# One attention-and-experts kernel: TensorE's loop reordered, pair 1 laid out ahead of the fifth weight load and rounded on POOL, the rotation table spread by a matmul, the masks shared

## The chip, the cores and the metric

The kernel runs on the 8 cores of one Trainium2 chip. Each core takes 4 of the 32 batches and computes them alone; all cores run the same program on their own data, with the weights and tables given to each. A core has five engines that run side by side: TensorE (PE, matmuls into PSUM), VectorE (DVE), ScalarE (ACT), POOL (GpSimd) and SyncE (SP, which only issues DMAs here). The metric is device time in microseconds of the slowest core. Before the change the median of 3 runs is 106.58 us (106.29 to 106.66).

## The reference

Per core x and the context are 4 batches of 64 channels by 256 positions. Everything is float32.

```python
# attention: 8 heads of 8 channels, rotary positions on q and k
xn = layernorm(x)                                   # over the 256 positions
q, k, v = Wq @ xn + bq, Wk @ c + bk, Wv @ c + bv    # 64x64 weights, c is the context
q, k = rotary(q), rotary(k)
p = softmax(q k^T / sqrt(8)); out = p v
x = x + tanh(g_xattn) * (Wo @ out + bo)
# 8 experts with 176 hidden units, the best two of each row
xn = layernorm(x); scores = xn @ Wg.T; w = softmax over the top 2
y = sum_e w[e] * (silu(xn @ W1[e].T) * (xn @ W2[e].T)) @ W3[e].T
x = x + tanh(g_ffn) * y
```

## The kernel before

**Tiling.** Two batches of 64 channels fill 128 partitions: a "pair". There are 2 pairs. The 16 head-and-batch combinations of a pair are worked in 4 groups of 4, so there are 8 groups; 0 to 3 belong to pair 0, 4 to 7 to pair 1. To keep float32 accuracy at TensorE's faster float32r type, queries and keys are split in rounded and remainder parts (three terms, held in `kq`). A small DMA per group (`lay`, L212) moves 96 partitions of them into the query tile `qS` and the key tile `kS`; the keys are then spread with masks into `kM`, one copy per head of the group. For groups 0 and 1 the engines do the masks (ScalarE and VectorE two each for group 0, POOL four for group 1); for the others DMAs do (`mask_groups`, L218), four per two groups. `kM` holds 4 groups, so the masks of groups 4 and 5 may only be written once group 1's transposed scores are done, those of 6 and 7 once group 3's are.

**A group's work.** `score(n, i)` (L333) computes scores of two heads, VectorE reduces them to row maxima (`row_max`, L753), TensorE turns these (`turn_max`, L358), ScalarE copies them as one more row of the query tile (`copy_max`, L598), `score_t(n, h)` (L366) computes the transposed scores of a head with the maximum subtracted, ScalarE takes the exponential (`expo`, L604), and `weigh(n, s)` (L375) multiplies with the values into `pv_bank`. `normalise` on VectorE divides after every second group, in four steps. Scores alternate between two banks (`s_bank`), transposed scores too (`st_bank`).

**The opening.** Layer norm of pair 0, projections on TensorE, rotation of pair 0 on VectorE (`rotate`, L707) with the table `tab`, rounding on ScalarE. Pair 1's projections are copied out by ScalarE (`copy_rope`), rotated on POOL (`rotate`, L937), rounded by ScalarE (`round_qk`, between the exponentials of groups 0 and 1), and the remainder is again POOL's. `warm` (L305) multiplies zeros, which keeps TensorE busy.

**The experts.** Eight up-weight and four down-weight pieces of 352 KB are loaded by SyncE into four staging buffers (`w_raw`); POOL splits each in a rounded and a remainder part (L959, L961, and L966, L968). A load from the fifth on waits for a split (`load_up`, L239). The FFN then runs on TensorE (`up`, `turn_h`, `down`).

**What sets the order.** Every engine's instruction list is written by hand and runs in order; semaphores link them. SyncE's list is one row too: a wait in it holds up all DMAs behind it, the fifth weight load being one of them:

```python
for i in range(RAW + 1):
    load_up(i)                 # L273: the fifth waits for up_split 1
...
for n in range(GPP, GROUPS):   # L281: pair 1 is laid out
    lay(sp, n, 0)
    lay(sp, n, 1)
```

## Time and profile before

| what | value |
|---|---|
| median of 3 runs | 106.58 us |
| profiled execution, device time | 106.65 us |
| span of its slowest core (core 7) | 104.9 us, mean granted clock 0.870 |
| other cores | 102.1 to 104.0 us, clocks 0.883 to 0.914 |
| busy: TensorE, VectorE, POOL, ScalarE | 77.3, 56.8, 45.3, 38.6 us (74, 54, 43, 37%) |
| DMA over the span | 8.08 MB; the rotation table 258.5 KB, 5.4 us to landing |
| an up-weight load, issue to landing | 4.7 us |
| a lay of keys, issue to landing | 2.5 us |

The profile is of one execution, on its slowest core. Times in it are microseconds from the first instruction of that core. A matmul row "x4" of 256 columns in float32r is four matmuls; an f32 matmul counts as two. "issue" is time in which the engine waited for nothing that the profile shows; here it mostly means a semaphore that several DMAs fill.

### The profile page before, as it was taken

Reading aid. Unit: us, or ns where it says so; the run is one execution under the profiler, and the core shown is the slowest. Engines: PE = TensorE matmul, PEld = TensorE weight load, DVE = VectorE, ACT = ScalarE, POOL = GpSimd, SP = SyncE. Lnnn points to the kernel's source line nnn. Section 1 sums busy time; section 2 is a strip of 40 time slices with the busy share of each in tenths; the row PEclk is TensorE's granted clock in tenths of the full one; section 3 lists DMA queues with packets and bytes.
Section 4 is the critical chain, followed back from the end, with each engine's and each line's share of the span. In section 5 each row is a group of like instructions: output and inputs, shape, how many; then the busy total and the mean of one; then the engine's idle time right before and its main releaser. Section 6 shows DMA issues by size and latency. Waiting matters only on the chain.

```text
span 104.9 us, 1526 instructions; the slowest of 8 cores (102.1 to 104.9 us)
## 1 busy us (share of the span) xinstructions
PE 77.3 (74%) x514; PEld 58.1 (55%) x514; DVE 56.8 (54%) x121; ACT 38.6 (37%) x80; POOL 45.3 (43%) x57
## 2 busy tenths in 40 slices
PE   5689286976962000089984799889999999999990
PEld 2167054874631000049551486445887989999990
DVE  4549671858440000044990348683499988858721
ACT  3264363167674000003645046766321433205210
POOL 7602396005569999709980053039800560000000
PEclk9999965599999555555699679999999999999999
DMA  1970561497000574295002691000000000000101
GB/s 35 222 209 2 129 172 38 83 323 185 6 0 0 156 189 114 57 235 176 0 15 62 172 322 63 3 0 0 6 0 0 0 0 0 0 6 0 50 0 50
DMA packets 6119, 8.08 MB, mean 77 GB/s; under 512 B 1056, under 2 KB 4448, under 8 KB 6112
## 3 DMA queue, kind: packets, MB, share of 16 engines
q1 hardware_dynamic: 5712, 7.63, 27.5%
q10 hardware_dynamic: 400, 0.36, 1.1%
q8 instruction: 4, 0.07, 0.2%
q14 instruction: 3, 0.02, 0.1%
HBM read 5.56 MB, written 0.26 MB: 56 GB/s over the span
## 4 chain that ended last, share of the span: by engine, by line
PE 51%; issue 13%; DVE 12%; DMA 10%; ACT 5%; POOL 4%; SPq 2%; DVEq 0%; POOLq 0%; ACTq 0%
PE st_bank L371 11%; PE s_bank L350 9%; PE s_bank L410 9%; PE pv_bank L386 8%; DMA tab<-in_table_a_dram 5%; DMA qS<-kq 5%; PE pv_bank L457 4%; PE aux L457 4%; ACT probs L604 2%; PE st_bank L447 2%; DVE h L842 2%; PE st_bank L308 2%; POOL wup_lo L961 2%; PE aux L314 2%; DVE rot_b L829 1%
## 5 line engine op out<-in xcount | busy, mean ns | idle before, releaser
L753 DVE TENSOR_REDUCE mpl<-s_bank 128x4 fp32r<-128x1024 f32 x16 | 19.5, 1226 | 30.0 <-PE s_bank L350 29.7
L604 ACT ACTIVATE probs<-st_bank 128x512 f32<-128x512 f32 x32 | 18.2, 598 | 31.0 <-PE st_bank L371 30.9
L350 PE MATMUL s_bank<-kM,qS 128*128 128x256 f32 x64 | 14.1, 353 | 18.0 <-issue 15.9
L350 PEld LDWEIGHTS s_bank<-kM,qS 128*128 128x128 f32 x64 | 11.5, 242 | 20.3 <-issue 17.5
L371 PE MATMUL st_bank<-qS,kM 128*128 128x256 f32 x64 | 14.7, 337 | 3.3 <-ACT qS L598 2.8
L371 PEld LDWEIGHTS st_bank<-qS,kM 128*128 128x128 f32 x64 | 10.1, 208 | 11.2 <-issue 6.9
L961 POOL TENSOR_TENSOR wup_lo<-w_raw,wup_hi 128x704 fp32r<-128x704 f32 (+1 forms) x8 | 13.5, 1684 | 0.7
L386 PE MATMUL pv_bank<-probs,vE 128*32 128x256 f32 x128 | 11.3, 436 | 0.5 <-ACT probs L604 0.5
L410 PE MATMUL s_bank<-wup_hi,xT_hi 128*128 128x352 f32 (+1 forms) x32 | 8.3, 342 | 0.4 <-DVE xT_lo L795 0.4
L410 PE MATMUL s_bank<-wup_hi,xT_lo 128*128 128x352 f32 (+1 forms) x32 | 7.7, 323 | 0.0
L410 PE MATMUL s_bank<-wup_lo,xT_hi 128*128 128x352 f32 (+1 forms) x32 | 7.7, 323 | 0.0
L959 POOL TENSOR_SCALAR wup_hi<-w_raw 128x704 fp32r<-128x704 f32 (+1 forms) x8 | 6.3, 784 | 3.0 <-DMA w_raw<-in_w_up_dram 3.0
L933 POOL TENSOR_SCALAR veps<-mv 128x1 f32<-128x1 f32 x4 | 0.9, 225 | 14.8 <-DVE mv L785 12.2
L968 POOL TENSOR_TENSOR wdn_lo<-w_raw,wdn_hi 128x704 fp32r<-128x704 f32 x4 | 6.8, 1702 | 0.3
L623 ACT ACTIVATE rot_a<-s_bank 128x352 f32<-128x352 f32 x8 | 3.7, 466 | 8.7 <-PE s_bank L410 8.7
L966 POOL TENSOR_SCALAR wdn_hi<-w_raw 128x704 fp32r<-128x704 f32 x4 | 3.1, 779 | 6.9 <-DMA w_raw<-in_w_down_dram 6.8
L842 DVE SCALAR_TENSOR_TENSOR h<-s_bank,wrow,rot_b 128x176 f32<-128x176 f32 x16 | 5.6, 394 | 0.8
L630 ACT ACTIVATE hT_hi<-st_bank 128x512 fp32r<-128x512 f32 (+1 forms) x6 | 3.4, 564 | 7.0 <-PE st_bank L447 6.9
L410 PEld LDWEIGHTS s_bank<-wup_hi,xT_hi 128*128 128x128 f32 x32 | 5.2, 189 | 1.4 <-issue 0.8
L308 PE MATMUL s_bank<-zeros_b 128*128 128x512 bf16 x14 | 4.8, 492 | 1.2 <-DVE zeros_b L857 1.2
L410 PEld LDWEIGHTS s_bank<-wup_hi,xT_lo 128*128 128x128 f32 x32 | 5.6, 188 | 0.0
L410 PEld LDWEIGHTS s_bank<-wup_lo,xT_hi 128*128 128x128 f32 x32 | 5.6, 188 | 0.0
(109 smaller groups left out, 128.7 us busy)
## 6 DMA issues: line engine op xcount, KB each, us to landing
w_raw<-in_w_up_dram SPq DMA_DIRECT2D x6, 352.0 KB, 4.7
w_raw<-in_w_down_dram SPq DMA_DIRECT2D x4, 352.0 KB, 5.4
kS<-kq SPq DMA_DIRECT2D x8, 96.0 KB, 2.5
w_raw<-in_w_up_dram SPq DMA_DIRECT2D x2, 356.0 KB, 3.9
qS<-kq SPq DMA_DIRECT2D x7, 96.0 KB, 2.3
kM<-kS SPq DMA_DIRECT2D x12, 48.0 KB
tab<-in_table_a_dram SPq DMA_DIRECT2D x1, 258.5 KB, 5.4
xt<-in_x_dram SPq DMA_DIRECT2D x2, 128.0 KB, 4.1
```

What stands on the lines that cost most here:

```text
L308: pe.matmul(to, zeros_b[:, 0:P], zeros_b[:], start=True, stop=True)
L350: mm = pe.matmul(s_bank[i][:, h, t * T:(t + 1) * T], qS[:, n, t * P:(t + 1) * P], kM[:, n % GPP, HP * i + h, :], start=True, stop=True)
L371: mm = pe.matmul(st_bank[h % 2][:, s * T:(s + 1) * T], kM[:, n % GPP, h, s * P:(s + 1) * P], qS[:, n, :], start=True, stop=True)
L386: mm = pe.matmul(pv_bank[Q * j:Q * j + Q, 0:T], vE[:, p, s, g * GH + j, :], probs[:, n % 2, j, s, :], start=first, stop=last_one)
L410: mm = pe.matmul(to, a[i](k), b[j](k), start=(first and n == 0 and k == 0), stop=(last and n == 2 and k == KD - 1))
L457: mm = pe.matmul(y_bank[p][:, 0:T], a[:, j % HBUF, i * P:(i + 1) * P], w[:, b0 + i, :], start=(b0 + i == 0 and m == 0), stop=(b0 + i == FC ...
L604: nc.scalar.activation(probs[:, n % 2, h, :, :].rearrange("p s t -> p (s t)"), st_bank[h % 2][:], ACT.Exp, scale=SCALE).then_inc(exp_done, 1)
L753: nc.vector.tensor_reduce(mpl[:, n % 2, :, at:at + HP].rearrange("p t h -> p h t"), s_bank[i][:].rearrange("p h (t s) -> p h t s", t=TC), ...
L842: last = nc.vector.scalar_tensor_tensor(h[:, p, e * HID:(e + 1) * HID], v_bank[m % 2][:, v0 + i * HID:v0 + (i + 1) * HID], wrow[:, p, e:e ...
L959: nc.gpsimd.tensor_scalar(up_piece(wup_hi, i), load_raw(i), 1.0, 0.0, ALU.mult, ALU.add).then_inc(up_rounded, 1)
L961: nc.gpsimd.tensor_tensor(up_piece(wup_lo, i), load_raw(i), up_piece(wup_hi, i).bitcast(F32), ALU.subtract).then_inc(up_split, 1)
L968: nc.gpsimd.tensor_tensor(dn_piece(wdn_lo, i), load_raw(UP_LOADS + i), dn_piece(wdn_hi, i).bitcast(F32), ALU.subtract).then_inc(dn_split, 1)
```

## The change

- **Rotation table.** It came as 128 partitions, a pattern of 8 repeated 16 times, with the biases behind it. It now comes as 8 partitions with a 0/1 matrix; one f32 matmul spreads it into PSUM, and ScalarE copies it to `turns`. The biases come with the projection weights.
- **Opening of TensorE.** 5 warming matmuls ahead instead of 7, 10 instead of 6 before the first score, and none behind it; pair 1's keys are projected ahead of the values; group 0's second score step stands ahead of pair 1's query projection.
- **TensorE's loop.** A round starts with the turned maximum of group n, and its transposed scores come in two pairs, with the weighing of group n-1 between.
- **Masks.** Group 1: ScalarE two, POOL two (POOL had four). The four mask DMAs of groups 2 and 3: two by SyncE, two by ScalarE.
- **Pair 1.** POOL rounds it (three steps for key and query each) instead of ScalarE. SyncE lays its keys, then its masks, then its queries, and only then the fifth weight load.
- **VectorE's normalise steps** stand at other places between the maxima.

```diff
     f = np.arange(T, dtype=np.float32)[:, None] * inv.astype(np.float32)[None, :]
     f = np.concatenate([f, f], axis=-1)
     sign = np.where(np.arange(KCH) < KCH // 2, -1.0, 1.0).astype(np.float32)
-    cos = np.tile(np.cos(f).T, (P // KCH, 1))
-    sin = np.tile((np.sin(f) * sign).T, (P // KCH, 1))
-    return np.concatenate([cos, sin], axis=1).astype(np.float32)
+    spread = np.tile(np.eye(KCH), (1, P // KCH))
+    return np.concatenate([np.cos(f).T, (np.sin(f) * sign).T, spread], axis=1).astype(np.float32)
...
-        cosT, sinT = tab[:, A_COS:A_COS + T], tab[:, A_SIN:A_SIN + T]
-        bias = [tab[:, A_BIAS + i:A_BIAS + i + 1] for i in range(5)]
+        tab = sb("tab", [KCH, A_ALL])
+        turns = sb("turns", [P, 2 * T])
+        cosT, sinT = turns[:, A_COS:A_COS + T], turns[:, A_SIN:A_SIN + T]
...
-        WARM_START, WARM_Q, WARM_LAY, WARM_FIRST = 7, 1, 6, 2
+        WARM_START, WARM_Q, WARM_LAY = 5, 1, 10
         GATE = 12
+        ROPE = 6
...
             sp.dma_start(xt[:, 0, :], x_d[0]).then_inc(x_in[0], 16)
+            sp.dma_start(tab[:], table_a).then_inc(tab_in, 16)
             sp.dma_start(wp[:, 0:2 * P + COLS], w_proj[:, 0:2 * P + COLS]).then_inc(wp_in[0], 16)
-            sp.dma_start(tab[:], table_a).then_inc(tab_in, 16)
             sp.dma_start(xt[:, 1, :], x_d[1]).then_inc(x_in[1], 16)
...
             sp.wait_ge(rope[0], 8)
             lay(sp, 1, 1)
-            for n in range(2, GPP):
-                lay(sp, n, 0)
-                lay(sp, n, 1)
+            for i in range(2):
+                for n in range(2, GPP):
+                    lay(sp, n, i)
             sp.wait_ge(k_laid[2], 16)
             sp.wait_ge(k_laid[3], 16)
             sp.wait_ge(k_filled, GPP - 2)
-            for j in range(GH):
+            for j in range(HP):
                 mask_groups(sp, j, 2, GPP, k_in[0])
-            for i in range(RAW + 1):
+            for i in range(RAW):
                 load_up(i)
             sp.wait_ge(k_in[0], 16 * GH)
-            sp.wait_ge(act_masked, HP)
+            sp.wait_ge(act_masked, 2 * HP)
             sp.wait_ge(dve_masked, HP)
-            sp.wait_ge(pool_masked, GH)
-            sp.wait_ge(rounded[1], 4)
-            sp.wait_ge(rope[1], 8)
+            sp.wait_ge(pool_masked, HP)
+            sp.wait_ge(rope[1], ROPE)
             for n in range(GPP, GROUPS):
                 lay(sp, n, 0)
-                lay(sp, n, 1)
             sp.wait_ge(k_laid[GPP], 16)
             sp.wait_ge(k_laid[GPP + 1], 16)
             sp.wait_ge(scored_t, 4 * HALF)
             for j in range(GH):
                 mask_groups(sp, j, 0, HALF, k_in[1])
-            for i in range(RAW + 1, UP_LOADS):
-                load_up(i)
+            sp.wait_ge(rope[1], 2 * ROPE)
+            for n in range(GPP, GROUPS):
+                lay(sp, n, 1)
+            load_up(RAW)
+            load_up(RAW + 1)
+            load_up(RAW + 2)
             sp.wait_ge(k_laid[GPP + 2], 16)
             sp.wait_ge(k_laid[GPP + 3], 16)
             sp.wait_ge(scored_t, 4 * GPP)
             for j in range(GH):
                 mask_groups(sp, j, HALF, GPP, k_in[2])
+            load_up(RAW + 3)
...
                 elif n == 1:
-                    pe.wait_ge(pool_masked, HP * (i + 1))
+                    if i == 0:
+                        pe.wait_ge(act_masked, 2 * HP)
+                    else:
+                        pe.wait_ge(pool_masked, HP)
...
             warm(WARM_START, s_bank[0][:, 0, :])
+            pe.wait_ge(tab_in, 16)
+            pe.matmul(aux[:], tab[:, A_SPREAD:A_SPREAD + P], tab[:, 0:2 * T], start=True, stop=True).then_inc(tab_spread, 1)
...
             pe.wait_ge(wp_in[2], 16)
+            project_k(1, s_bank[1][:, 0, :])
             for p in range(PAIRS):
                 project_v(p)
-            project_k(1, s_bank[1][:, 0, :])
...
             warm(WARM_LAY, s_bank[0][:, 0, :])
             score(0, 0)
+            pe.wait_ge(gates_ready, 1)
+            pe.wait_ge(rope_copied, 2)
+            score(0, 1)
             for r in range(2):
                 project_q(1, aux, r)
-            pe.wait_ge(gates_ready, 1)
             pe.wait_ge(rope_copied, 4)
-            score(0, 1)
-            warm(WARM_FIRST, st_bank[0][:])
             score(1, 0)
-            turn_max(0)
-            warm(WARM_FIRST, st_bank[0][:])
-            score(1, 1)
-            score_t(0, 0)
-            score_t(0, 1)
-            score_t(0, 2)
-            score(2, 0)
-            score_t(0, 3)
-            turn_max(1)
             last = GROUPS - 1
-            for n in range(2, last + 1):
-                score(n, 1)
-                score_t(n - 1, 0)
-                score_t(n - 1, 1)
-                weigh(n - 2, 0)
-                if n == last:
+            for n in range(last):
+                turn_max(n)
+                score(n + 1, 1)
+                if n:
+                    weigh(n - 1, 0)
+                score_t(n, 0)
+                score_t(n, 1)
+                if n + 2 <= last:
+                    score(n + 2, 0)
+                if n:
+                    weigh(n - 1, 1)
+                score_t(n, 2)
+                score_t(n, 3)
+                if n == last - 1:
                     project_out(0)
-                score_t(n - 1, 2)
-                if n < last:
-                    score(n + 1, 0)
-                weigh(n - 2, 1)
-                score_t(n - 1, 3)
-                turn_max(n)
-
-
+
+
+            turn_max(last)
             weigh(last - 1, 0)
             score_t(last, 0)
...
+            act.wait_ge(tab_spread, 1)
+            nc.scalar.activation(turns[:], aux[:], ACT.Identity).then_inc(tab_copied, 1)
...
             nc.scalar.activation(tg[:], gts[:], ACT.Tanh).then_inc(tanh_g, 1)
-            mask_k(0)
-            mask_k(2)
             copy_rope(0)
+            mask_k(0, 0)
+            mask_k(0, 2)
+            mask_k(1, 0)
+            mask_k(1, 1)
+            act.wait_ge(k_laid[2], 16)
+            act.wait_ge(k_laid[3], 16)
+            act.wait_ge(k_filled, GPP - 2)
+            for j in range(HP, GH):
+                mask_groups(act, j, 2, GPP, k_in[0])
+            copy_rope(1)
+            copy_max(0)
+            expo(0, 0)
+            expo(0, 1)
             for p in range(PAIRS):
                 copy_v(p)
-            copy_rope(1)
-            copy_max(0)
-            for h in range(GH):
-                expo(0, h)
-            round_qk(1, 0)
+            expo(0, 2)
+            expo(0, 3)
             last = GROUPS - 1
                 copy_max(n)
                 for h in range(GH):
                     expo(n, h)
-                if n == 1:
-                    round_qk(1, 1)
...
-            dve.wait_ge(tab_in, 16)
+            dve.wait_ge(tab_copied, 1)
+            dve.wait_ge(wp_in[0], 16)
...
             for n in range(GROUPS):
-                r = n // SLOTS - 2
+                r = (n - 3) // SLOTS
                 row_max(n, 0)
-                if r >= 0 and n % SLOTS == 0:
-                    normalise(r, 0)
-                if r >= 0 and n % SLOTS == 1:
+                if n >= 4 and n % SLOTS == 0:
+                    normalise(r, 1)
+                    normalise(r, 2)
                     normalise(r, 3)
                 row_max(n, 1)
-                if r >= 0 and n % SLOTS == 0:
-                    normalise(r, 1)
-                    normalise(r, 2)
+                if n >= 3 and n % SLOTS == 1:
+                    normalise(r, 0)
...
+            def round_qk(i):
+                at = ROPE * i
+                pool.wait_ge(rope[1], at + 3)
+                nc.gpsimd.tensor_scalar(kq[:, 1, i, 0, :], rot_a[:, 1, i, :], 1.0, 0.0, ALU.mult, ALU.add).then_inc(rope[1], 1)
+                nc.gpsimd.tensor_scalar(kq[:, 1, i, 2 - i, :], rot_a[:, 1, i, :], 1.0, 0.0, ALU.mult, ALU.add).then_inc(rope[1], 1)
+                pool.wait_ge(rope[1], at + 5)
                 nc.gpsimd.tensor_tensor(kq[:, 1, i, 1 + i, :], rot_a[:, 1, i, :], kq[:, 1, i, 0, :].bitcast(F32),
                                         ALU.subtract).then_inc(rope[1], 1)
...
-            pool.wait_ge(tab_in, 16)
+            pool.wait_ge(tab_copied, 1)
             inverse_root(1, ln1, root1, mv, veps, rstd)
+            rotate(0)
             pool.wait_ge(wp_in[0], 16)
             pool.wait_ge(ks_zeroed, 1)
             pool.wait_ge(k_laid[1], 16)
-            for j in range(GH):
+            for j in range(HP, GH):
                 nc.gpsimd.tensor_scalar(kM[:, 1, j, :], kS[:, 1, :].bitcast(F32), mask_at[:, j:j + 1], one_at[:, j:j + 1],
                                         ALU.mult, ALU.add).then_inc(pool_masked, 1)
-            rotate(0)
-            remainder(0)
+            round_qk(0)
             rotate(1)
-            remainder(1)
+            round_qk(1)
```

The main loop of TensorE, one round in the old order (aux takes the turned maximum, L350 scores, L371 transposed scores, L386 weighs):

```order
L362 MATMUL aux<-ident_r,mpl 128x128 x2
L350 MATMUL s_bank<-kM,qS 128x256 x4
L371 MATMUL st_bank<-qS,kM 128x256 x4
L386 MATMUL pv_bank<-probs,vE 32x256 x4
L371 MATMUL st_bank<-qS,kM 128x256 x2
L350 MATMUL s_bank<-kM,qS 128x256 x4
L386 MATMUL pv_bank<-probs,vE 32x256 x4
L371 MATMUL st_bank<-qS,kM 128x256 x2
```

and one round in the new order, where the same calls have the lines L370, L358, L379 and L394:

```order
L370 MATMUL aux<-ident_r,mpl 128x128 x2
L358 MATMUL s_bank<-kM,qS 128x256 x4
L394 MATMUL pv_bank<-probs,vE 32x256 x4
L379 MATMUL st_bank<-qS,kM 128x256 x4
L358 MATMUL s_bank<-kM,qS 128x256 x4
L394 MATMUL pv_bank<-probs,vE 32x256 x4
L379 MATMUL st_bank<-qS,kM 128x256 x4
```

The first weighing has moved ahead of the first two transposed scores, and the last two transposed scores stand together at the end.

SyncE's list from the masks of groups 2 and 3 on, old order (L220 masks, L242 up loads, L216 lays):

```order
L220 DMA kM<-kS 24x2x256 x4
L242 DMA w_raw<-in_w_up_dram 128x712 x2
L242 DMA w_raw<-in_w_up_dram 128x704 x3
L216 DMA kS<-kq 96x1x256
L216 DMA qS<-kq 96x1x256
L216 DMA kS<-kq 96x1x256
L216 DMA qS<-kq 96x1x256
L216 DMA kS<-kq 96x1x256
L216 DMA qS<-kq 96x1x256
L216 DMA kS<-kq 96x1x256
L216 DMA qS<-kq 96x1x256
L220 DMA kM<-kS 24x2x256 x4
```

and the new order, down to the masks of groups 6 and 7 and the last up load (L222 masks, L244 up loads, L218 lays):

```order
L222 DMA kM<-kS 24x2x256 x2
L244 DMA w_raw<-in_w_up_dram 128x712 x2
L244 DMA w_raw<-in_w_up_dram 128x704 x2
L218 DMA kS<-kq 96x1x256 x4
L222 DMA kM<-kS 24x2x256 x4
L218 DMA qS<-kq 96x1x256 x4
L244 DMA w_raw<-in_w_up_dram 128x704 x3
L222 DMA kM<-kS 24x2x256 x4
L244 DMA w_raw<-in_w_up_dram 128x704
```

One load of 704 columns has moved from ahead of the lays to behind them, and the four key lays, the masks and the four query lays follow each other in this order.

## Rows read from the trace of the kernel before

**Rows 1.** The page: granted clock in 40 slices of 2.62 us, three groups of instructions.

```profile
PEclk9999965599999555555699679999999999999999
...
L753 DVE TENSOR_REDUCE mpl<-s_bank 128x4 fp32r<-128x1024 f32 x16 | 19.5, 1226 | 30.0 <-PE s_bank L350 29.7
L604 ACT ACTIVATE probs<-st_bank 128x512 f32<-128x512 f32 x32 | 18.2, 598 | 31.0 <-PE st_bank L371 30.9
...
L961 POOL TENSOR_TENSOR wup_lo<-w_raw,wup_hi 128x704 fp32r<-128x704 f32 (+1 forms) x8 | 13.5, 1684 | 0.7
```

**Rows 2.** Chain that ended last, in order of time: start us, us, what.

```profile
1.62 5.43 DMA tab<-in_table_a_dram
...
16.81 1.19 PE s_bank L350 x4
...
34.02 0.33 SPq L242
...
35.30 2.77 DMA qS<-kq
38.07 6.82 issue
44.89 1.19 PE s_bank L350 x4
...
56.15 2.06 issue
58.21 1.00 PE s_bank L350 x4
...
62.12 0.66 PE st_bank L371 x4
...
63.80 0.47 PE s_bank L350 x4
...
66.37 0.74 PE st_bank L371 x4
...
73.56 1.26 PE s_bank L410 x6
```

**Rows 3.** Waits of all engines and of SyncE: total us, times, longest.

```profile
PE s_bank L350 <- issue: 15.9, 3, 12.8
...
SPq L242 <- POOL wup_lo L961: 13.1, 1, 13.1
```

**Rows 4.** Timeline, 5 to 19 us: start us, us, engine, line, operation, idle before.

```profile
5.09 1.13 PE L314 MATMUL st_bank<-ct,wp 128*128 128x256 f32 x4 [0.93 <-DMA wp<-in_w_proj_dram]
...
13.42 0.74 PE L350 MATMUL s_bank<-kM,qS 128*128 128x256 f32 x4 [2.16 <-DMA qS<-kq]
...
15.34 0.72 POOL L941 TENSOR_TENSOR rot_a<-rot_a,tab 128x256 f32<-128x256 f32 x1
...
18.94 15.40 SPq L242 DMA_DIRECT2D w_raw<-in_w_up_dram  x5
```

**Rows 5.** Timeline, 28 to 54 us: TensorE, POOL and SyncE.

```profile
28.09 0.50 PE L371 MATMUL st_bank<-qS,kM 128*128 128x256 f32 x2
...
30.50 0.93 POOL L955 TENSOR_SCALAR xres<-xt,tgo 128x256 f32<-128x256 f32 x2
...
53.38 3.29 SPq L220 DMA_DIRECT2D kM<-kS  x4
```

**Rows 6.** Busy time by stretch (us, PE, PEld, DVE, ACT, POOL), granted clock, DMA share, GB/s.

```profile
19.00:26.00 7.00, 5.46 (x34) 4.61 (x33) 5.08 (x5) 3.75 (x9) 1.26 (x2) 0.86 0.77 215
51.00:52.00 1.00, 1.00 (x9) 0.92 (x6) 1.00 (x1) 0.14 (x1) 1.00 (x1) 0.69 0.00 0
```

**Rows 7.** Timeline of VectorE's normalising product, 50 to 64 us.

```profile
50.56 1.65 DVE L769 TENSOR_TENSOR oT<-oT,rden 128x128 f32<-128x128 f32 x1
...
63.58 0.50 DVE L769 TENSOR_TENSOR oT<-oT,rden 128x128 f32<-128x128 f32 x1
```

53 lines of the change are left out of this document (24 added, 29 removed).

## The prediction

> **What bounds the kernel now.** I read the granted clock and busy shares of all cores first, then the chain of waits in order of time, then SyncE's own waits, then the timeline of two stretches. The profiled execution took 106.65 us, its slowest core's span 104.9 us; 1.75 us lie around the span. The median of the runs shown is 106.58 us, so the sum below, made against 106.65, needs no correction that matters.
>
> The chain [rows 2] shows where TensorE stands still: its longest idle time is 12.8 us and ends at 44.89 [rows 2, 3], so it has run out of pair 0 at 32.1. Then pair 1 has to be laid out. SyncE issues its DMAs in the order of the code, and ahead of pair 1 stands the fifth weight load, which needs a staging buffer that POOL frees only with its first split. That wait is 13.1 us long on SyncE's queue [rows 3]: the load goes out at 34.02, the lays follow, the query of group 4 lands at 38.07, and another 6.82 us pass as "issue" until TensorE starts at 44.89 [rows 2]. Those 6.82 us are the rest of the lays and four mask DMAs of 0.8 us each, all queued on SyncE. A second, smaller stop of 2.06 us stands at 56.15 for the masks of groups 6 and 7 [rows 2]. After each stop the clock is at its lower level for a time. In the row of granted clock, 40 slices of 2.62 us, it stands below 9 tenths in the slices of 13.1 to 21.0 us, 34.1 to 52.4 and 57.7 to 62.9 [rows 1]; after the long stop it comes back within 51 to 52 us [rows 6]. From 73.56 us, the first gated-FFN matmul, to the end of the span are 31.3 us in which nothing that the diff touches takes part.
>
> I therefore follow five moments: the first score (13.42), the end of group 1's transposed scores (28.09 + 0.50 = 28.6), the first score of group 4 (44.89), that of group 6 (58.21), and the FFN's start (73.56) [rows 2, 4, 5].
>
> **First score: 13.42 to about 12.7.** VectorE's rotation began at 7.08 because the rotation table landed at 7.05, 5.43 us after its issue [rows 2]. The table is now 8 partitions of 640 columns (20 KB), second in SyncE's row, and TensorE spreads it. Below, the landing can't beat the shortest sort in the trace, above it can't be worse than now; I take 2.5 to 3 us like the small lays (2.77 for a 96-partition one [rows 2]), landing by 4.0. The spreading matmul is an f32 one with 512 columns; 2 x 256 columns of two projections take 1.13 us [rows 4], so about 1.0, and ScalarE's copy of 128x512 costs an activation of 598 ns [rows 1]: ready by 5.6 to 5.7. The new limit is the key projection, which needs the projection weights (they came at 5.09 and are now third instead of second, one issue slot of 0.43 us later, but without 258 KB behind them) and ended at 6.22 [rows 4]. So the rotation starts at 6.3 to 6.5 instead of 7.08. I take 0.7 earlier; the bounds are 0 and 0.9. The masks of group 0 and the ten warming matmuls fit inside this time, and ScalarE, which now copies pair 1's key before it masks, has its first mask at 12.5, just before the query lands at 12.7.
>
> **End of group 1's transposed scores: 28.6 to about 24.5.** Three edits act here. (1) The second half of group 0's scores no longer waits for the query projection of pair 1 and ScalarE's copy of it: it follows the first half at 13.5 instead of at 16.81 [rows 2]. (2) The four warming batches of the old order, two pairs of which stand on the chain, are gone. (3) ScalarE now issues two of the four mask DMAs of groups 2 and 3, so they go out in two queues from about 14.2, for 1.7 us each, where one queue took 3.29 us for such four [rows 5]. What is late next: the score of group 1 waits for ScalarE's copies of pair 1's query, and ScalarE has the two extra masks (0.5 us each, an estimate from the 598 ns of an activation of twice the columns) and two DMA issues (1.7) in front, so it is done at 16.7; the first maximum is turned at 17.5. Then two rounds. In the first, ScalarE has its value copies (0.8 us) between the exponentials, so I count 2.5 us; the second 4.3: 17.5 + 2.5 + 4.3 = 24.3, and 24.5 with the small waits. Bounds: 23.5, and 27 if the clock falls there as it did in the slice from 13.1.
>
> **Group 4's first score: 44.89 to about 30.4.** POOL does pair 1's rotation before its two masks of group 1 (it had four), and rounds itself. Its chain: first product at 11.7 (it was 15.34 [rows 4]), three operations of 0.72, two masks and two roundings of 0.5 to 0.6 (the nearest row is 0.93 for two such tensor-scalar steps [rows 5]) and a subtraction of 0.72: keys ready at 16.9; three operations, two roundings, one subtraction more: queries at 20.9. The rounding costs POOL 4 x 0.5 us and takes four activations and two waits from ScalarE. POOL's residual pieces end at about 21.9 instead of 30.50 + 0.93 [rows 5], so each weight split comes some 9 us sooner. SyncE issues the key lays from about 17.7 to 20.2. They stand behind four weight loads, issued from 16 us where they were issued from 18.94 [rows 4]; in 19 to 26 us the DMA moved 215 GB/s [rows 6], 1.4 MB in 5 to 6.5 us, so the keys land by 22.5 to 23. The masks of groups 4 and 5 overwrite what group 1 still reads, so they wait for the 24.5. From that event to the next score the old trace has one clean case: SyncE waited for the end of group 3's transposed scores, the four mask DMAs run 3.29 us from 53.38 [rows 5], and the score starts at 58.21 [rows 2]: 4.8, or 4.9 us with the wait's own lag. Here the query lay of group 4 is queued behind the masks: 24.5 + 3.4 + 2.5 for its landing = 30.4. TensorE runs out at about 26.8, so a stop of 3.6 us stays where 12.8 were. Bounds: 29 and 33.
>
> The Trainium skill, "DMA: Bandwidth & Descriptors", section "Two DMAs through the same engine are not ordered", says that descriptors of one ring start in order though they overlap. By it the key lays would start only when the weight loads ahead have been started, which is what the 22.5 to 23 already assumes from the moved bytes; it speaks against putting four loads ahead of the keys, and the second rival is what it costs if they drain later.
>
> **Group 6's first score: 58.21 to about 43.8.** After the stop the clock is low for 3.5 us (0.6 and 0.7 in two slices of 2.62 [rows 1]) to 6.5 (44.89 to within 51 to 52 [rows 2, 6]). A score step of 4 matmuls is 1.19 us then against 0.47 at the full level [rows 2]. Rest of the round at the low clock: 1.2 score, 1.0 weighing, 1.2 transposed scores: 33.8. The new round at full clock, from one turned maximum: 1.05 until ScalarE has finished the two exponentials of the group before (598 ns each [rows 1]), 0.6 weighing, 0.5 two transposed scores, 0.57 score, 0.6 weighing, 0.5 two more: 3.8 us. The old one was 66.37 - 62.12 = 4.3, with a score, a weighing and a transposed score between ScalarE's exponentials and the next maximum behind the last of them [rows 2]. VectorE needs 2 x 1226 ns for the maxima [rows 1] and 0.7 on average for normalising, 3.2, so it is close but not the bound. A round wholly at the low clock is some 7; I take 5.2 for this one: 39.0. Then again 4.9 for the masks: 43.8. Bounds: 42 and 47.
>
> The normalising product of VectorE took 1.65 us while POOL was subtracting, and 0.50 alone [rows 7]. In the new order it stands with two others between two maxima. The Trainium skill, "SBUF — State Buffer", section "Who interferes with whom", says that a VectorE instruction with two SBUF inputs contends with a POOL one that reads SBUF; by it POOL's earlier splits would slow this product. At 1.15 us a time it can happen in up to three rounds, and moves a round's end only where VectorE is last: bounds 0 and 2 us for the whole, I take 0.
>
> **FFN's start: 73.56 to about 58.9.** The old distance from 58.21 is 15.35. Two rounds save 0.5 each, and the last part gives some of that back, as its residual, statistics, root and transpose follow one another in the old way: 15.1. Weights: the last up load is issued after the second masks, about 42.3, lands 4.7 later and is split by 49.6 (1684 ns for the subtraction [rows 1] and about half of that for the rounding, 2.5), well before 58.9; the down pieces need two more splits by some 70. POOL is no bound. The tail keeps its 31.3 us: 58.9 + 31.3 = 90.2 of span, and with 1.75 **92.0 us**.
>
> **The rivals.**
> *The clock falls in the opening as well.* The stop from 15.3 to 16.7 is 1.4 us, and the warming batches are gone. For it: the slices from 13.1 us on, after an idle time of 2.16 us that ends with the first score [rows 1, 4]. Against: the ten warming matmuls remove exactly that stop. Price: the 7 us to 24.5 are over half TensorE work, +2.5, and the later moments follow: 94.5.
> *Keys land late.* If the four weight loads hold the ring until after 24.5, or the small lays take 3 us more, masks and query slip by as much: 95. For it, the order in the ring; against, 215 GB/s and 1.5 us of slack.
> *The stops are shorter.* If the low clock lasts only 3 us after group 4's stop and rounds come to 3.6: 1.5 + 1.0 + 0.5 less: 89.
> *The loop itself brings nothing, or VectorE bounds it* through the contended product and normalising: rounds of 4.5 to 5 us, five times: 97 or more.
> *Slower than before.* One mechanism: the clock, once down after group 6's stop, doesn't come back in the FFN. There TensorE is nearly continuously busy for 31.3 us and six up matmuls take 1.26 [rows 2]; at half the clock that adds some 28 us: 119. It decides once about 15 us of TensorE work more than now run at the lower level. Against: the clock came back after each of three stops here [rows 1].
>
> **How the numbers follow.** Forecast 0.60 (own range 90.2 to 94), clock in the opening 0.15, late keys 0.09, shorter stops 0.10, VectorE-bound loop 0.05, slower 0.01. The range 89.0 to 96.5 holds the forecast and most of its neighbours. About 0.3% (0.3 us) is what a measurement tells from no change; all cases but the last are far below: faster 0.98, within 0.3% 0.01, slower 0.01.
>
> **What would show it.** In the new profile: SyncE's 13.1 us wait gone; the first score near 12.7; the four mask DMAs near 24.5 and the score of group 4 near 30.4, released by the query's landing; score of group 6 near 43.8; FFN from 58.9; the stretch after it 31.3 us long. A keys landing after 24.5, a low clock in 15 to 24 us, or VectorE as the releaser of the turned maxima would each put the fault at its step; a TensorE stop of over 5 us before group 4 would make the sum wrong.

## The result: 97.2 us, faster, and outside the range

The changed kernel takes 97.22 us (median of 4, 96.68 to 97.77) against 106.44 us for the kernel before (median of 4, 105.60 to 106.66). The ratio is 0.913, with a 95% interval of 0.904 to 0.922. The forecast was 92.0 us with a range of 89.0 to 96.5: the sign is right, about 9 us were gained where 14.6 were forecast, and the time lies outside the range. The profiled execution took 96.78 us with a span of 95.0 us, so 1.78 us lie around the span, against 1.75 before. Medians here are of all runs; ratios and their intervals leave out runs in which the cores of one die show a lower granted clock and take longer.

The page of the changed kernel (slowest core, core 6; same slices and groups as [rows 1], slices now 2.38 us wide):

```profile
PE   5899995688883199981699989589999899999990
PEclk9999999999999655999555999999999999999999
...
L605 ACT ACTIVATE probs<-st_bank 128x512 f32<-128x512 f32 x32 | 17.4, 600 | 20.2 <-PE st_bank L379 20.2
L761 DVE TENSOR_REDUCE mpl<-s_bank 128x4 fp32r<-128x1024 f32 x16 | 19.2, 1215 | 5.4 <-PE s_bank L358 5.4
```

TensorE's long stop before group 4 has shrunk to two slices (3 and 1 tenths busy), and VectorE now waits 5.4 us for scores where it waited 29.7. Two dips of the granted clock remain, one after each stop for masks.

The chain that ended last (start us, us, what), pieces that answer to [rows 2]:

```profile
1.16 2.69 DMA tab<-in_table_a_dram
3.90 2.07 PE aux L473 x2
5.97 2.01 PE st_bank L319 x4
...
15.03 0.98 ACT kM L579 x2
16.02 1.62 ACTq L222
...
30.64 2.28 DMA qS<-kq
32.92 0.04 issue
32.96 1.22 PE s_bank L358 x4
...
43.15 2.70 issue
45.85 1.19 PE s_bank L358 x4
...
60.64 0.98 DVE xn L797
...
63.04 1.27 PE s_bank L418 x6
```

The same five moments that the prediction follows, from these rows, [rows 2, 4, 5] and the timeline:

| moment (start, us) | before, core 7 | forecast | after, core 6 | miss of the step itself |
|---|---|---|---|---|
| first score | 13.42 | 12.7 | 15.69 | +3.0 |
| end of group 1's transposed scores | 28.6 | 24.5 | 27.1 | -0.4 |
| group 4's first score | 44.89 | 30.4 | 32.96 | 0.0 |
| group 6's first score | 58.21 | 43.8 | 45.85 | -0.5 |
| FFN | 73.56 | 58.9 | 63.04 | +2.1 |
| end of the span | 104.9 | 90.2 | 95.0 | +0.7 |

The last column is the step's length against the forecast length. The steps sum to the 4.8 us of the span, but for rounding. Three are too short in the forecast (opening, last rounds, tail), and the middle, which held the main argument, came out within half a microsecond on this core.

SyncE's waits in the changed kernel, as in [rows 3]:

```profile
SPq L286 <- PE st_bank L379: 2.8, 1, 2.8
...
SPq L244 <- POOL wup_lo L972: 0.4, 2, 0.2
```

The fifth load's 13.1 us wait is down to 0.2 at most. On this core SyncE now waits 2.8 us for group 1's transposed scores, and the four mask DMAs follow them.

### The profile page after: what moved, and what is told of

It is laid out like the page before. It is cut to its first block, busy times and chain, and to the rows that moved or that the text cites. A ratio compares the mean times of both kernels' runs of the same rounds, so it can differ in the third digit from the quotient of the medians.

```text
span 95.0 us, 1527 instructions; the slowest of 8 cores (93.1 to 95.0 us)
## 1 busy us (share of the span) xinstructions
PE 78.6 (83%) x514; PEld 58.4 (61%) x514; DVE 58.0 (61%) x121; ACT 37.7 (40%) x79; POOL 46.0 (48%) x59
## 4 chain that ended last, share of the span: by engine, by line
PE 54%; DVE 15%; DMA 7%; issue 7%; ACT 6%; SPq 5%; ACTq 3%; POOL 1%; DVEq 0%
PE s_bank L418 9%; PE st_bank L379 9%; PE pv_bank L394 9%; PE s_bank L358 7%; PE pv_bank L465 4%; PE aux L465 4%; PE st_bank L319 4%; SPq L222 3%; ACT probs L605 3%; DMA tab<-in_table_a_dram 3%; ACTq L222 3%; DMA qS<-kq 2%; PE aux L473 2%; PE st_bank L455 2%; DVE h L850 2%
## 5 line engine op out<-in xcount | busy, mean ns | idle before, releaser
L605 ACT ACTIVATE probs<-st_bank 128x512 f32<-128x512 f32 x32 | 17.4, 600 | 20.2 <-PE st_bank L379 20.2
L761 DVE TENSOR_REDUCE mpl<-s_bank 128x4 fp32r<-128x1024 f32 x16 | 19.2, 1215 | 5.4 <-PE s_bank L358 5.4
L358 PE MATMUL s_bank<-kM,qS 128*128 128x256 f32 x64 | 13.0, 332 | 8.8 <-DMA qS<-kq 3.6
L358 PEld LDWEIGHTS s_bank<-kM,qS 128*128 128x128 f32 x64 | 10.3, 223 | 10.5 <-DMA qS<-kq 5.1
L379 PEld LDWEIGHTS st_bank<-qS,kM 128*128 128x128 f32 x64 | 9.6, 210 | 7.2 <-issue 5.0
L972 POOL TENSOR_TENSOR wup_lo<-w_raw,wup_hi 128x704 fp32r<-128x704 f32 (+1 forms) x8 | 13.6, 1705 | 0.7
L379 PE MATMUL st_bank<-qS,kM 128*128 128x256 f32 x64 | 13.1, 329 | 0.0
L394 PE MATMUL pv_bank<-probs,vE 128*32 128x256 f32 x128 | 11.7, 447 | 1.1 <-ACT probs L605 1.1
L770 DVE STREAM_TRANSPOSE oT<-pv_bank 128x256 f32<-128x256 f32 x4 | 1.8, 448 | 12.4 <-PE pv_bank L394 12.4
L313 PE MATMUL s_bank<-zeros_b 128*128 128x512 bf16 x16 | 5.3, 474 | 1.2 <-DVE zeros_b L865 1.2
```

The lines of the kernel that those rows point to most:

```text
L358: mm = pe.matmul(s_bank[i][:, h, t * T:(t + 1) * T], qS[:, n, t * P:(t + 1) * P], kM[:, n % GPP, HP * i + h, :], start=True, stop=True)
L379: mm = pe.matmul(st_bank[h % 2][:, s * T:(s + 1) * T], kM[:, n % GPP, h, s * P:(s + 1) * P], qS[:, n, :], start=True, stop=True)
L394: mm = pe.matmul(pv_bank[Q * j:Q * j + Q, 0:T], vE[:, p, s, g * GH + j, :], probs[:, n % 2, j, s, :], start=first, stop=last_one)
L605: nc.scalar.activation(probs[:, n % 2, h, :, :].rearrange("p s t -> p (s t)"), st_bank[h % 2][:], ACT.Exp, scale=SCALE).then_inc(exp_done, 1)
L761: nc.vector.tensor_reduce(mpl[:, n % 2, :, at:at + HP].rearrange("p t h -> p h t"), s_bank[i][:].rearrange("p h (t s) -> p h t s", t=TC), ...
L972: nc.gpsimd.tensor_tensor(up_piece(wup_lo, i), load_raw(i), up_piece(wup_hi, i).bitcast(F32), ALU.subtract).then_inc(up_split, 1)
```

## The experiments

Twelve kernels were run. Eleven of them were timed in further runs beside the kernel before, on the same chip; the kernel before had a median of 106.2 to 106.3 us in these three batches. The changed kernel itself was timed in an earlier batch, so it is compared with them through the ratios. Where one step is judged, it is read on all eight cores.

### Is the slow opening a matter of the warming batches?

In the changed kernel, the spreading matmul and the projections behind it run at half speed. Timeline of TensorE in the changed kernel, core 6:

```profile
1.18 2.31 PE L313 MATMUL s_bank<-zeros_b 128*128 128x512 bf16 x5 [1.18 <-DVE zeros_b L865]
...
3.90 2.07 PE L473 MATMUL aux<-tab 8*128 8x512 f32 x2 [0.40 <-DMA tab<-in_table_a_dram]
...
5.90 2.08 PE L319 MATMUL st_bank<-ct,wp 128*128 128x256 f32 x4
```

The key projection took 1.13 us in the trace of the kernel before [rows 4]; here it is 2.08. The granted-clock row of the page is no help here: the trace holds no record of the clock until it first rises, and the row prints that gap as full. The first record stands at 10.95 us on this core and at 8.96 to 10.46 on the others; on cores 5 and 7, which have it at 8.96 and 8.99, the query projection took 1.35 and 1.37 us instead of 1.91. In the kernel before it stands at 3.83 to 4.64 on four cores and at 8.56 to 10.09 on the other four.

First experiment:

```diff
-        WARM_START, WARM_Q, WARM_LAY = 5, 1, 10
+        WARM_START, WARM_Q, WARM_LAY = 7, 1, 10
```

> The changed kernel with 7 warming batches ahead of the spreading matmul instead of 5. Theory A (in the changed kernel TensorE enters the opening at the lower clock because its first busy stretch was cut from 3.0 to 2.3 us): the spreading matmul begins near 4.2 us and the key projection of pair 0 takes about 1.1 us instead of 2.08, the query projection 1.0 instead of 1.91, the first score comes at 13.5 to 14.3 us instead of 15.69, and the time falls by 1.2 to 2.2 us, to about 95 to 96 us. Rival B (an f32 matmul over 8 rows, or the projections behind it, are slow for another reason): the durations stay at 2.1, 2.1 and 1.9 us, the first score moves by at most 0.3 us, the time stays at 96.7 to 97.5 us.

Measured: 99.14 us (97.71 to 99.67), ratio 0.933 (0.923 to 0.943), against 0.913 (0.904 to 0.922) for the changed kernel. No gain, which is against theory A; that it is slower is likely and not shown, as the intervals all but touch and the lowest run lies inside the changed kernel's own range. Core by core: on two of eight cores the spreading matmul took 1.12 and 1.16 us, the key projection 1.13, and the first score came at 13.6 and 14.4 us. On the other six they took 2.07 and 2.08, and the first score came at 15.6 to 16.1. The slowest core was one of the six (97.8 us of span); its timeline shows a further wait, for the masks of groups 2 and 3, and half speed behind it:

```profile
23.58 0.83 PE L358 MATMUL s_bank<-kM,qS 128*128 128x256 f32 x4 [1.77 <-DMA kM<-kS]
24.21 1.05 PE L379 MATMUL st_bank<-qS,kM 128*128 128x256 f32 x4
```

Why that DMA came late on this core was not tested. The two cores with the early first score ended at 95.0 and 94.5 us, later than all of the others but the slowest (93.3 to 94.3). On both the clock fell again right behind the first score, from 14.63 to 18.04 and from 14.16 to 17.58 us, and on both it was low for 6.8 us around the end of each of the two stops. So two more batches quicken the opening of some cores, and that lead is gone by the end.

Second experiment, in the kernel before:

```diff
-        WARM_START, WARM_Q, WARM_LAY, WARM_FIRST = 7, 1, 6, 2
+        WARM_START, WARM_Q, WARM_LAY, WARM_FIRST = 5, 1, 6, 2
```

> The kernel before with 5 warming batches instead of 7, nothing else. Theory A: its key projection, 1.13 us before, takes about 2.0 us, the query projection 1.9 instead of 1.03, and the time grows by 0.5 to 1.5 us. Rival B: the projections keep 1.1 and 1.0 us, the time stays at 106.5 us.

Measured: 106.19 us, one run. The key projection took 2.07 or 2.08 us on all eight cores. In the kernel before with its 7 batches it took 1.13 or 1.14 on four cores (0, 3, 6 and 7) and 2.07 or 2.08 on four. So the projections' price expected by theory A is there. The expected growth of the time is not seen, though one run cannot exclude it. In the kernel before, the start does not decide the end either: its slowest core, 7, has its first score at 13.42 us, earlier than five of the others, and a low clock from 14.07 to 20.90.

Together, the key projection ran at the full level with 7 batches on 4 of 8 cores in the kernel before, on 1 of 8 in e3_before_lays_first below, which has the same opening, and on 2 of 8 in e1_warm7. With 5 batches it did so on none of the 88 cores of eleven traces. The trace from which I read 1.13 us was of one of the lucky cores.

### How much does the order on SyncE bring alone?

```diff
-            for i in range(RAW + 1):
+            for i in range(RAW):
                 load_up(i)
...
-            for i in range(RAW + 1, UP_LOADS):
+            for i in range(RAW, UP_LOADS):
                 load_up(i)
```

> The kernel before with one edit on SyncE: the fifth weight load stands behind pair 1's lays and the masks of groups 4 and 5; rounding stays on ScalarE, four masks of group 1 on POOL, the old loop. Theory A (the 13.1 us wait for the fifth load was what held pair 1): SyncE then waits for POOL's last subtraction at 30.4 us, group 4's query is laid at 31.1, its first score comes about 4 us earlier, at 40.5 to 41, and the time is 102 to 103.5 us, a third of the whole change's gain. Rival B (the order alone brings most of the gain): the time is below 100 us. Rival C (the lays wait for something else anyway): 105.5 us or more.

Measured: 102.77 us (102.22 to 102.97), beside 106.34 (104.66 to 106.78) for the kernel before: 3.6 us by the medians, 2.4 between the lowest runs, as theory A had it. The chain of its slowest core:

```profile
29.40 0.73 POOL kq L950
30.14 0.03 SPq L280
30.17 0.03 issue
30.20 0.67 SPq L216
30.87 0.05 issue
30.92 2.35 DMA qS<-kq
33.27 7.03 issue
40.31 1.19 PE s_bank L350 x4
```

With the load out of the way, SyncE waits for POOL's last subtraction of pair 1, which follows ScalarE's rounding; then come the same 7 us of lays and masks in one row. TensorE's stop is 8.5 to 8.8 us over the cores instead of 12.7 to 12.9. So the order of the fifth load alone gives about 40% of the change's gain by the medians, and a quarter by the lowest runs.

### And the rounding on POOL?

The changed kernel, with pair 1 rounded by ScalarE again:

```diff
             expo(0, 2)
             expo(0, 3)
+            round_1(0)
...
                 for h in range(GH):
                     expo(n, h)
+                if n == 1:
+                    round_1(1)
...
-                nc.gpsimd.tensor_scalar(kq[:, 1, i, 0, :], rot_a[:, 1, i, :], 1.0, 0.0, ALU.mult, ALU.add).then_inc(rope[1], 1)
-                nc.gpsimd.tensor_scalar(kq[:, 1, i, 2 - i, :], rot_a[:, 1, i, :], 1.0, 0.0, ALU.mult, ALU.add).then_inc(rope[1], 1)
-                pool.wait_ge(rope[1], at + 5)
+                pool.wait_ge(rounded1, 2 * i + 1)
```

> The changed kernel with pair 1 rounded on ScalarE as before the change, two activations behind group 0's exponentials and two behind group 1's, POOL only subtracting. Theory A (the rounding on POOL frees pair 1's keys from ScalarE's queue): the keys are laid from 25.5 us instead of 21.75, the masks of groups 4 and 5 follow at 28.5 to 29.5 instead of 27.2, ScalarE's next copy of a maximum is 0.7 us later, group 4's first score is 1 to 2 us later and the time 1 to 2.5 us above the changed kernel, 98 to 99.5. Rival B (the keys have slack up to 27.2 us, and only the order on SyncE counts): within 0.5 us of the changed kernel.

Measured: 99.36 us (99.10 to 99.69), ratio 0.936 (0.931 to 0.940), against 0.913 (0.904 to 0.922) for the changed kernel: 2.1 us slower by the medians. On its slowest core the keys are laid from 26.11 us instead of 21.75 and the masks follow from 29.43 instead of 27.23; group 4's first score comes at 34.1 to 35.6 us over the cores, where the changed kernel has 32.9 to 33.2. On every core the masks go out within 0.1 us of the second key lay's landing, 0.8 to 2.0 us after group 1's transposed scores have ended. Theory A holds: the keys have little slack or none. The order and the rounding together are 5.7 of the 9.2 us by the medians; the rest was not taken apart further.

### Does the new order of rounds save anything?

The changed kernel, with the old loop of TensorE:

```diff
-            for n in range(last):
-                turn_max(n)
-                score(n + 1, 1)
-                if n:
-                    weigh(n - 1, 0)
...
+            for n in range(2, last + 1):
+                score(n, 1)
+                score_t(n - 1, 0)
+                score_t(n - 1, 1)
+                weigh(n - 2, 0)
```

> The changed kernel with TensorE's old loop of rounds (without the old warming batches), everything else as changed. Theory A (the new order of rounds saves 0.2 to 0.5 us in each round at the full clock, by taking a weighing out from between ScalarE's last exponentials and the next maximum): group 1's transposed scores end 0.5 to 1 us later than 27.15, and the time is 1.5 to 3 us above the changed kernel, 98.5 to 100 us. Rival B (the rounds are hidden behind the two stops for masks, and the old loop takes its project_out earlier): the time is within 0.7 us of the changed kernel, or lower.

Measured: 97.87 us (97.57 to 98.42), ratio 0.923 (0.916 to 0.930); the changed kernel's 0.913 (0.904 to 0.922) overlaps it. The FFN starts at 62.7 to 63.8 us over the cores, in the changed kernel at 61.1 to 63.0. So the new order brings 0.65 us by the medians, not shown beyond the uncertainty; rival B's reading. The rounds do get shorter: in the changed kernel turned maxima stand at 22.87 and 26.98, with 4.1 us between them, in the kernel with the held clock below at 35.99 and 39.96, and in the old loop at 23.15 and 27.66 (core 6). The forecast had 3.8. But behind the old loop's rounds both stops are shorter, 3.0 to 3.1 us instead of 3.6 to 4.0 and 2.1 to 2.3 instead of 2.7 to 2.8, since TensorE then has 2.7 to 2.8 us of work left when the masks go out, and 2.0 to 2.2 in the new order.

### What does the spreading matmul bring?

The changed kernel, with the table loaded whole, as 128 partitions, third in SyncE's row:

```diff
-            sp.dma_start(tab[:], table_a).then_inc(tab_in, 16)
             sp.dma_start(wp[:, 0:2 * P + COLS], w_proj[:, 0:2 * P + COLS]).then_inc(wp_in[0], 16)
+            sp.dma_start(turns[:], table_a).then_inc(tab_in, 16)
...
-            pe.wait_ge(tab_in, 16)
-            pe.matmul(aux[:], tab[:, A_SPREAD:A_SPREAD + P], tab[:, 0:2 * T], start=True, stop=True).then_inc(tab_spread, 1)
...
-            act.wait_ge(tab_spread, 1)
-            nc.scalar.activation(turns[:], aux[:], ACT.Identity).then_inc(tab_copied, 1)
```

> The changed kernel with the rotation table loaded whole, 128 partitions of 512 columns, third in SyncE's row, as before the change; no spreading matmul and no copy by ScalarE, 5 warming batches. Theory A (the spreading matmul stands ahead of the key projection and takes 2.07 us at the lower clock, which costs more than the table's later landing): the key projection starts when its weights land, near 5.0 us, the rotation at 7.1 to 7.3 instead of 8.1, the first score is at 14 to 15 us on most cores instead of 15.4 to 15.9, and the time falls by 0.5 to 1.5 us. Rival B (the spread table is a gain, as the change has it): the table lands at 7.3 or later, first score unchanged or later, time equal or up to 0.7 us higher than the changed kernel.

Measured: 97.74 us (97.36 to 99.30), ratio 0.922 (0.913 to 0.932). VectorE's rotation starts at 7.33 us (core 4) and the first score comes at 14.5 to 15.5 us, 0.3 to 1 us earlier than in the changed kernel: the step goes as theory A says. The time does not follow, and a small loss is as likely as none. The slowest core (96.3 us of span) had the earliest first score of all, and then a low clock from 20.32 to 27.15 us, with a round of 5.5 us between the turned maxima at 23.01 and 28.48. On six others the keys of pair 1 are what takes the lead away or most of it: group 1's transposed scores end at 26.25 to 26.84, but the second key lay lands 0.4 to 1.1 us later, and only then do the masks go out. Chain of core 1, where they end at 26.25:

```profile
20.24 7.09 DMA kS<-kq
...
27.39 0.86 SPq L221
```

That lay took 7.1 us to land; a lay of keys took 2.5 in the kernel before. Four weight loads had been issued ahead of it.

### Queries ahead of the masks

```diff
+            sp.wait_ge(rope[1], 2 * ROPE)
+            for n in range(GPP, GROUPS):
+                lay(sp, n, 1)
             sp.wait_ge(k_laid[GPP], 16)
             sp.wait_ge(k_laid[GPP + 1], 16)
             sp.wait_ge(scored_t, 4 * HALF)
             for j in range(GH):
                 mask_groups(sp, j, 0, HALF, k_in[1])
-            sp.wait_ge(rope[1], 2 * ROPE)
-            for n in range(GPP, GROUPS):
-                lay(sp, n, 1)
```

> The changed kernel with SyncE's four query lays of pair 1 ahead of the masks of groups 4 and 5 instead of behind them. Theory A (group 4's first score waits for its query, queued behind four mask DMAs of 3.36 us): the queries are issued from 24.4 to 27.0 us, the masks still from 27.2, the score of group 4 comes 0.8 to 1.2 us earlier with the masks as its releaser, and the time falls by 0.5 to 1.2 us. Rival B (the masks land as late as the query): no move, within 0.3 us.

Measured: 97.45 us (96.97 to 97.58), ratio 0.920 (0.912 to 0.927), no difference from the changed kernel. TensorE's stop before group 4 is 2.9 to 3.7 us instead of 3.6 to 4.0, with "issue" (the masks) as what ended it on the profiled core. The mechanism is there on most cores, with half a microsecond; the gain is lost behind it.

### The two stops, filled

```diff
                 if n + 2 <= last:
+                    if n + 2 in (GPP, GPP + HALF):
+                        pe.wait_ge(reduced, 2 * (n + 2) - 1)
+                        warm(14 if n + 2 == GPP else 10, s_bank[0][:, 0, :])
                     score(n + 2, 0)
```

> The changed kernel with zero matmuls (14 batches of 512 columns ahead of group 4's first score, 10 ahead of group 6's, some 3.0 and 2.2 us) in TensorE's two stops. Theory A (the lower clock after each stop costs the rounds behind it): after group 4's first score the steps take 0.47 to 0.74 us instead of 1.2, the score of group 6 comes 1.5 to 2.5 us after the same start earlier, the FFN starts 3 to 4.5 us earlier, and the time falls to 92.5 to 94.5 us. Rival B (the rounds are bound by ScalarE and VectorE, the clock hardly matters): the time falls by less than 1 us. Rival C (zeros do not hold the clock): durations and time unchanged.

Measured: 93.62 us (93.28 to 94.17), ratio 0.885 (0.877 to 0.893), 3.6 us below the changed kernel. No other single edit to the changed kernel gained as much. Busy time by stretch (us, PE, PEld, DVE, ACT, POOL, granted clock, DMA share, GB/s), first the changed kernel, core 6:

```profile
33.00:38.00 5.00, 5.00 (x28) 3.50 (x30) 2.67 (x5) 1.46 (x3) 2.06 (x3) 0.50 0.86 224
46.00:51.00 5.00, 5.00 (x30) 3.36 (x30) 2.81 (x5) 1.46 (x3) 2.98 (x3) 0.50 0.79 281
52.00:57.00 5.00, 4.75 (x47) 3.02 (x46) 2.70 (x4) 3.41 (x7) 1.04 (x1) 1.00 0.17 64
```

then the filled kernel, core 5:

```profile
34.00:39.00 5.00, 4.57 (x42) 3.25 (x46) 3.38 (x6) 2.26 (x5) 0.97 (x2) 1.00 0.69 198
45.00:50.00 5.00, 4.63 (x46) 3.24 (x46) 3.45 (x6) 2.33 (x5) 2.82 (x3) 1.00 0.81 278
```

In 5 us behind a stop the changed kernel starts 28 or 30 matmul pieces at a clock of 0.50, the filled one 42 and 46 at 1.00. Timeline of the filled kernel at the first stop:

```profile
29.83 3.19 PE L313 MATMUL s_bank<-zeros_b 128*128 128x512 bf16 x14
34.19 0.73 PE L358 MATMUL s_bank<-kM,qS 128*128 128x256 f32 x4 [1.16 <-DMA qS<-kq]
```

The first score step behind the stop takes 0.73 us, against 1.22 at 32.96 above. The stop itself is not shorter: from real work to real work it is 3.6 us on four cores and 4.1 to 4.3 on the four where the keys landed 0.3 to 0.7 us after group 1's transposed scores had ended. The clock is what the fill changes, and the cores also come together: spans of 91.1 to 92.0 us instead of 93.1 to 95.0, with mean clocks of 0.98 to 1.00 where the changed kernel has 0.93 to 0.96. Much of what the cores differed by was thus the clock. In the changed kernel it is low for 6.8 us around each stop's end on cores 0, 1, 4 and 6 (spans 94.5 to 95.0), for 3.4 us on cores 2 and 5 (93.2 and 93.1), and for one of each on 3 and 7 (94.3 and 94.8).

### Pair 0's output projection earlier

```diff
                 score_t(n, 1)
+                if n == last - 1:
+                    project_out(0)
...
-                if n >= 3 and n % SLOTS == 1:
+                if n >= 3 and n % SLOTS == 1 and n < GROUPS - 1:
                     normalise(r, 0)
...
             residual_stats(0)
+            normalise(REGIONS - 2, 0)
```

> The changed kernel with pair 0's output projection moved from the end of round 6 to behind its first two transposed scores, and VectorE's residual and statistics of pair 0 ahead of the transpose of region 2. Theory A (the FFN's start hangs on the chain output projection, residual, statistics, root, normalising, transpose, which began late): the distance from the last turned maximum to the FFN falls from 4.7 to about 4.0 us, the FFN starts 0.7 to 1.2 us earlier, and the time falls by as much. Rival B (another chain, the last exponentials, then sets the start): less than 0.4 us.

Measured: 96.94 us (95.67 to 97.49), ratio 0.912 (0.900 to 0.924), not to be told from the changed kernel. From the last turned maximum to the FFN it takes 4.3 us on all cores instead of 4.7, and the round ahead of it 4.1 instead of 4.4: 0.7 us in the step. The stretch from the FFN to the end falls from 31.9 or 32.0 us to 31.2 on all cores as well; the account of the tail below says why. Both together are within what the cores differ by.

### POOL's masks ahead of its rotation, with the stops filled

```diff
-            rotate(0)
             pool.wait_ge(wp_in[0], 16)
...
+            rotate(0)
             round_qk(0)
```

> The changed kernel with the two stops filled (14 and 10 zero batches) and POOL's two masks of group 1 ahead of its rotation of pair 1's keys, as before the change. Theory A (POOL's two-input products from 13.8 us on slow VectorE's normalising of pair 1 and its two masks of group 0, 0.81 and 1.62 us where they took 0.41 and 0.73): VectorE's two steps take 0.41 and 0.7 to 0.8 us again, the first score comes 0.3 to 1.2 us earlier against the rotation's start, pair 1's keys about 0.5 to 1 us later; the time is within 1 us of the filled kernel's 93.6. Rival B (those durations have another cause): 0.81 and 1.62 stay.

Measured: 93.71 us (93.53 to 94.02), ratio 0.884 (0.880 to 0.889), the same as the filled kernel. VectorE's timeline, first in the changed kernel (core 6), where POOL multiplies from 13.82 us, then in this one (core 4):

```profile
13.89 0.81 DVE L712 TENSOR_SCALAR xn<-xt,mv,rstd 128x256 f32<-128x256 f32 x1 [0.96 <-POOL rstd L943]
14.62 1.62 DVE L751 TENSOR_SCALAR kM<-kS,wp 128x256 fp32r<-128x256 f32 x2
```

```profile
13.59 0.41 DVE L715 TENSOR_SCALAR xn<-xt,mv,rstd 128x256 f32<-128x256 f32 x1 [0.96 <-POOL rstd L946]
13.92 0.73 DVE L754 TENSOR_SCALAR kM<-kS,wp 128x256 fp32r<-128x256 f32 x2
```

POOL's earlier rotation doubles the length of three VectorE instructions, 1.3 us in all, and the first two of them stand ahead of the first score. It is a wait for the end of POOL's product: on core 6 of the changed kernel POOL's three products end at 14.55, 15.29 and 16.10 us, and VectorE's three steps at 14.70, 15.43 and 16.24.

Taking it away puts the first score at 14.6 to 15.8 us instead of 15.6 to 16.4. Counted from the start of VectorE's rotation, on the cores whose query projection took 1.91 us, it comes 0.5 us earlier (7.1 us behind it instead of 7.6 in the filled kernel). The lead is lost at group 1's first score, which waits for ScalarE's copy of pair 1's query:

```profile
19.40 1.23 PE L358 MATMUL s_bank<-kM,qS 128*128 128x256 f32 x4 [2.77 <-ACT rot_b L590]
```

That copy stands behind ScalarE's two mask DMAs, which go out at 15.9 to 16.7 us against 15.9 to 16.8 in the filled kernel. TensorE waits 1.7 to 2.8 us there instead of 1.0 to 1.3, and group 1's first score comes at 19.1 to 19.8 us against 19.2 to 20.0.

### Three edits together, and the full table with them

The stops filled (11 and 10 batches), the queries ahead of the masks, the output projection early:

> The changed kernel with three edits together: the stops filled (11 and 10 zero batches), the queries laid ahead of the masks of groups 4 and 5, and the output projection of pair 0 earlier. Theory A (with the clock held, the small savings, hidden under its changes so far, add up): group 4's first score comes 0.6 to 1.0 us earlier than in the filled kernel, the last turned maximum to the FFN takes 4.2 instead of 4.6 us, the time is 91.8 to 92.8 us against 93.6. Rival B (VectorE or ScalarE bounds the rounds): 93.3 us or more.

Measured: 90.86 us (90.69 to 91.59, 5 runs), ratio 0.856 (0.852 to 0.860), the best of all, 2.8 us below the filled kernel and 6.4 below the changed one. The first turned maximum behind the stop comes at 33.65 to 34.90 us over the cores (34.62 to 35.99 with the filled stops alone, 35.70 to 36.33 in the changed kernel), and the FFN at 57.2 to 58.6. The two edits that changed nothing measurable by themselves bring more than expected once the clock holds. On the means over the cores, about 1.0 us of it lies ahead of group 4's first score, 0.8 between it and the FFN, and 0.8 behind the FFN's start.

With the full table on top:

> The three edits together, and the rotation table loaded whole by DMA with no spreading matmul. Theory A (the spreading matmul at the lower clock, 2.07 us, delays the key projection and all behind it; the time did not show it because the clock later differed from core to core): rotation at 7.3 to 7.6 us instead of 8.1 to 8.5, first score 0.6 to 1.0 us earlier, and with the clock held the time is 0.5 to 1.0 us below the kernel with the three edits alone. Rival B (the opening's lead is lost at the masks or at the stop before group 4): within 0.3 us.

Measured: 91.62 us (91.21 to 92.39), ratio 0.866 (0.859 to 0.873): slower by 0.8 us by the medians, which neither theory had, though the two intervals just overlap. The FFN starts at 56.3 to 56.7 us on five cores, about 1 us earlier than without it, but at 57.2, 57.9 and 58.2 on the others. Those had their key projection at 5.5 to 5.8 us, when the first weights landed; with the small table the key projection starts at 5.7 to 6.5 on every core. The full table makes most cores faster and leaves the slowest no better. On its two slowest cores, 2 and 4, the masks of groups 4 and 5 go out at 28.22 and 28.54 us, 1.25 and 0.95 us after group 1's transposed scores have ended, as the key lays (from 21.75 and 22.36) and the query lays ahead of them in SyncE's row run until 28.1 and 28.4. On the others that gap is 0.1 to 0.9 us. The same is seen without the table, on the slowest core of the three edits alone (28.30, 1.35 us late). Why the slowest core ends later with the table than without stays open.

## Why the prediction missed, step by step

**First score: 12.7 forecast, 15.69 measured. The first step that failed.** The forecast said that the rotation would start at 6.3 to 6.5 us, with 1.0 us for the spreading matmul and 1.13 for the key projection [rows 4], and let the whole step move only earlier, by 0 to 0.9 us. The table did land at 3.85, as said. Both matmuls then ran at the lower clock, 2.07 and 2.08 us, one behind the other, so the rotation started at 8.12: 1.7 us of the 3.0. That the half-speed opening depends on the warming stretch is shown by the counts over cores (e1_warm7, e2_before_warm5); what makes the clock rise early on some cores and not on others is not. I priced a matmul from one core's row and didn't ask whether the others agreed; the trace of before had the answer, with 2.07 or 2.08 us on cores 1, 2, 4 and 5. Core 6 of e1_warm7, where both ran at the full level (1.12 and 1.13 us), started its rotation at 6.46.

Another 0.7 us goes with the query projection, which is at the lower clock too, 1.91 us against 1.03: in e9_filled_masks_first, where nothing slows VectorE, the rotation's start to the first score takes 7.1 us on the cores with 1.91, and 6.3 on core 4, with 1.37. The last 0.5 us are VectorE's waits beside POOL's earlier rotation, shown by e9_filled_masks_first. I had put this contention at the normalising of the attention output, with 0 to 2 us and 0 in the sum [rows 7], and missed the place where the change moved a POOL product beside VectorE. The Trainium skill, "SBUF — State Buffer", section "Who interferes with whom", counts VectorE instructions in a two-port mode among those that contend with POOL. The one-input step that takes 0.41 us alone and 0.81 beside the product would agree with that. Beside POOL's one-input masks, though, VectorE's masks kept 0.41 to 0.50 us each, and that they run in such a mode no run here shows.

**End of group 1's transposed scores: 24.5 forecast, 27.1 measured, of which 3.0 are inherited.** Length of the step right within 0.4 us. The clock did not fall there on the profiled core.

**Group 4's first score: the length of 5.9 us is right, with some luck.** Masks from 27.23, queries from 30.64, landed at 32.92. The main mechanism holds as told: the wait of 13.1 us gone, a stop of 3.6 us left, the query as its releaser. The order of the fifth load gives 3.6 us of the time alone by the medians (e3_before_lays_first), the rounding on POOL 2.1 (e12_act_rounds).

What the length hides is that the keys were late. They were to be laid from 17.7 us and to land by 22.5 to 23. On core 6 POOL had them ready at 18.88 (forecast 16.9), SyncE laid them from 21.75, and those of groups 4 and 5 landed at 26.26 and 26.63, half a microsecond ahead of group 1's end. On five of the other seven cores the second landed 0.02 to 0.23 us after that end, and the masks waited for it. Chain of core 0, where group 1 ends at 27.04:

```profile
21.00 6.27 DMA kS<-kq
27.27 0.02 SPq L286
...
27.32 0.86 SPq L222
```

From issue to landing the four key lays took 4.2 to 5.2 us on core 6 and 5.4 to 6.7 on core 0, where the forecast had some 5 with the four weight loads ahead. By what the forecast itself set as the sign of late keys, a landing after 24.5, this was the case of its second rival. Part of it has the opening's cause: POOL's first product was at 13.82, not 11.7. It cost little because the late first score had moved group 1's end too; where the opening was quicker, in e5_full_table, it took the lead away.

**Group 6's first score: the length of 13.4 was forecast, 12.9 measured.** The low clock after the stop lasted from 32.96 to 38.26. Over the cores the length is 12.1 to 13.5 us.

**FFN: a distance of 15.1 forecast, 17.2 measured. The second step that failed.** The forecast took the old 15.35 us, 0.5 less for each of two rounds, with some of that given back, and so kept the old stretch at the low clock, which ended 3.65 us after group 6's first score. Two things are wrong in that. First, the clock now stays low until 51.91, 6.1 us after that score. On cores 2, 5 and 7, where the low stretch is as short as before (3.4 us in all), the distance is 16.05 to 16.08; on the other five it is 17.0 to 17.2. So 1.1 of the 2.1 us are the clock. The length of the stop doesn't decide it: these three cores stopped as long as the others (2.7 to 2.8 us, against 2.0 to 2.1 before), and core 0 of the kernel before had 6.8 us at the low level after a stop of 1.99. At the full clock throughout, the distance is about 14.9 us (45.14 to 59.99 in the filled kernel). Second, the other 1.0 us is work: the last round takes 4.43 us, as before (4.41), so it saves nothing, and the turned maximum to FFN takes 4.7 instead of 4.0 us, since the output projection had moved behind the last transposed scores; 0.4 of these e8_out_early gave back.

**Tail: 31.3 forecast, 32.0 measured. The third.** The forecast took it as untouched. One VectorE subtraction of 128x1 (L813, 1.06 us where 0.40 stood before) makes up the difference. It has two inputs, and in both kernels it ends 0.01 to 0.02 us after a POOL subtraction of a weight piece does, on every core: at 65.80 after 65.78 here, at 75.65 after 75.64 before. Timelines of POOL and VectorE, first in the changed kernel (core 6), then in the kernel before (core 7):

```profile
64.06 1.72 POOL L979 TENSOR_TENSOR wdn_lo<-w_raw,wdn_hi 128x704 fp32r<-128x704 f32 x1
64.74 1.06 DVE L813 TENSOR_TENSOR rt<-top 128x1 f32<-128x1 f32 x1
```

```profile
73.91 1.73 POOL L968 TENSOR_TENSOR wdn_lo<-w_raw,wdn_hi 128x704 fp32r<-128x704 f32 x1
75.25 0.40 DVE L805 TENSOR_TENSOR rt<-top 128x1 f32<-128x1 f32 x1
```

The change has moved the FFN's start against POOL's row: POOL's subtraction starts 1.02 us after it here and 0.35 before, so VectorE comes to its step 1.0 us ahead of POOL's end instead of 0.4. In e8_out_early it comes 0.3 ahead, and the tail is 31.2. This is the contention of the prediction's [rows 7], priced at 0 in the sum, in a place where it was not looked for.

**The range.** Its rivals named a low clock, contention and longer rounds, each alone with a chance of its own, but put the low clock behind the first score, where the profiled core has none, and the contention at the normalising alone. The metric takes the slowest of eight cores, and cores differ in their clock: the fastest core of the changed kernel (93.1 us) was already above the forecast span of 90.2. A forecast for the slowest core has to start from the slower of the two durations wherever cores differ, and the upper end from several of them together.

## What to carry to other kernels

Where a hand-ordered DMA queue holds an urgent transfer behind a wait that it does not need, move it first; it was worth 3.6 of 9 us here by the medians, at the cost of two changed loop bounds. Then ask what the moved transfer now queues behind: the key lays, behind four weight loads, took 4.2 to 7.1 us to land. Look at TensorE's stops twice: once for their own length, and once for the clock in the rounds behind them. Filling two stops of 3.6 and 2.7 us with zero matmuls gave 3.6 us without shortening either, and only then did the smaller edits show in the time. Before pricing a step from a row, read it on all cores, above all when the time is that of the slowest.

## What the runs showed of the hardware that I had not expected

- The trace has no record of TensorE's clock until it first rises, and the page's row prints that gap as full. In the changed kernel the row is 9 in all of the first slices, while the key projection takes 2.08 us where 1.13 was seen at the full level, and the first record stands at 10.95 us. In the opening only durations and the first record tell the level.
- When the clock rises differs between cores of one execution with the same instructions: at 3.8 to 4.6 us on four cores of the kernel before and at 8.6 to 10.1 on the other four, with 7 zero batches from 1.18 us on (3.0 to 3.2 us) on each.
- After a stop of the same length the low level lasted 3.4 us on some cores and 6.8 on others (changed kernel, second stop, 2.7 to 2.8 us everywhere).
- A VectorE step beside a POOL product with two inputs ends only when that product has ended: 0.14 to 0.16 us after it for one-input steps in SBUF (0.41 becomes 0.81 us, and two masks 1.62 instead of 0.73), and 0.01 to 0.02 us after it for the 128x1 subtraction, whether that took 0.34, 0.40 or 1.06 us. POOL's own masks at the same time left VectorE's at 0.41 to 0.50 each.
